# A two-layer graph attention kernel: the second layer's weights prepared in units 2 to 15 and kept in DRAM, and v plain with its bias in the bank in the first and last unit

**Trace summary.** The page is one execution under the profiler, slowest core; times in us unless marked ns, Lnnn a source line. Parts: engine busy times, 40 slices in busy tenths (PEclk is TensorE's granted clock), DMA queues, the critical chain, the costliest instruction groups (busy, mean ns, idle before and its releaser), DMA issues.

```text
span 2354.8 us, 53532 instructions
## 1 busy us (share of the span) xinstructions
PE 2284.6 (97%) x21712; PEld 1814.7 (77%) x21712; DVE 1778.1 (76%) x3320; ACT 921.7 (39%) x1721; POOL 939.0 (40%) x988
## 2 busy tenths in 40 slices
PE   6899999999999999999989999999999999999996
PEld 6678877778877788877776778877778877778874
DVE  8877777777777777776868677777677777777776
ACT  6344344343343343343434334333334333334321
POOL 3343443453443444443354344343344343344320
PEclk9999999999999999999999999999999999999998
DMA  7344433444434444435353454554454544544431
GB/s 222 81 88 104 103 81 92 108 92 103 105 79 95 105 93 103 103 78 122 98 154 96 115 122 115 129 118 112 115 122 115 129 115 115 115 122 115 128 82 60
DMA packets 458391, 255.96 MB, mean 109 GB/s; under 512 B 403616, under 2 KB 407712, under 8 KB 458144
## 3 DMA queue, kind: packets, MB, share of 16 engines
q1 hardware_dynamic: 458144, 252.54, 44.3%
HBM read 104.60 MB, written 50.33 MB: 66 GB/s over the span
## 4 chain that ended last, share of the span: by engine, by line
PE 82%; DVE 11%; issue 3%; ACT 2%; POOL 1%; DMA 1%; SPq 0%; DVEq 0%; ACTq 0%; POOLq 0%
PE ps_a L1715 9%; PE ps_a L1713 9%; PE ps_a L1711 9%; PE ps_b L1715 5%; PE ps_b L1713 5%; PE ps_b L1711 5%; PE ps_a L1725 5%; PE ps_a L1729 4%; PE ps_a L1727 4%; PE ps_d L1715 2%; PE ps_d L1713 2%; PE ps_d L1711 2%; PE ps_b L1727 2%; PE ps_b L1729 2%; PE ps_b L1725 2%
## 5 line engine op out<-in xcount | busy, mean ns | idle before, releaser
L620 POOL TENSOR_TENSOR ring<-xr,ring 128x384 f16<-128x384 f32 x488 | 489.5, 1017 | 695.6 <-ACT ring L786 695.5
L1711 PE MATMUL ps_a<-hop,w_hi 128*128 128x256 f16 x2160 | 588.8, 273 | 4.1 <-issue 2.8
L1715 PE MATMUL ps_a<-hop,w_lo 128*128 128x256 f16 x2160 | 588.8, 273 | 0.0
L1713 PE MATMUL ps_a<-hop,w_hi 128*128 128x256 f16 x2160 | 588.8, 273 | 0.0
L834 ACT ACTIVATE m_hi<-stage 128x512 f16<-128x512 f32 x270 | 169.3, 627 | 380.1 <-DVE stage L1181 219.9
L1193 DVE TENSOR_TENSOR m_lo<-stage,m_hi 128x512 f16<-128x512 f32 x270 | 210.7, 780 | 130.8 <-ACT m_hi L834 130.7
L1711 PE MATMUL ps_b<-hop,w_hi 128*128 128x256 f16 x1080 | 294.4, 273 | 1.0 <-DVE stage L1175 1.0
L1715 PE MATMUL ps_b<-hop,w_lo 128*128 128x256 f16 x1080 | 294.4, 273 | 0.0
L1713 PE MATMUL ps_b<-hop,w_hi 128*128 128x256 f16 x1080 | 294.4, 273 | 0.0
L786 ACT ACTIVATE ring<-xr 128x384 f16<-128x384 f32 x488 | 246.6, 512 | 68.8 <-DMA hop<-ring 57.1
L1711 PEld LDWEIGHTS ps_a<-hop,w_hi 128*128 128x128 f16 x2160 | 211.4, 98 | 40.0 <-issue 3.3
(11 more groups left out here) (350 smaller groups left out, 5451.8 us busy)
## 6 DMA issues: line engine op xcount, KB each, us to landing
h_rows<-z SPq DMA_DIRECT2D x64, 384.0 KB, 3.0
xr<-h_rows SPq DMA_DIRECT2D x64, 384.0 KB, 3.8
xr<-x_rows SPq DMA_DIRECT2D x62, 384.0 KB, 3.9
res<-x_rows SPq DMA_DIRECT2D x62, 384.0 KB, 4.1
out<-z SPq DMA_DIRECT2D x62, 384.0 KB, 2.9
mask<-adj_rows SPq DMA_DIRECT2D x32, 256.0 KB, 2.7
hop<-ring SPq DMA_TRANSPOSE x488, 2.8
hop<-w_chunks SPq DMA_DIRECT2D x20, 384.0 KB, 6.7
```

The source lines that it names most:

```text
L620: nc.gpsimd.tensor_tensor(to[:, 1, :], piece_at(pair_rows(r), i), to[:, 0, :], ALU.subtract).then_inc(s_lo, 1)
L1711: nc.tensor.matmul(to, w_hi[:, w, k, at], h[:, k, :], start=(fresh and oo == 0 and k == 0), stop=False, skip_group_check=True)
L1713: nc.tensor.matmul(to, w_hi[:, w, k, at], h[:, HK + k, :], start=False, stop=False, skip_group_check=True)
L1715: ins = nc.tensor.matmul(to, w_lo[:, w, k, at], h[:, k, :], start=False, stop=(k == HK - 1), skip_group_check=True)
```

**Starting point.**

- median of 3 executions: 2354.24 us (2353.15 to 2358.48)
- profiled execution, own time: 2356.5 us
- its span in the profile: 2354.8 us
- mean granted TensorE clock: 0.993
- TensorE matmul busy: 2284.6 us (97%)
- VectorE busy: 1778.1 us (76%)
- ScalarE busy: 921.7 us (39%)
- GpSimd busy: 939.0 us (40%)
- DMA: 255.96 MB, mean 109 GB/s
- chain that ended last: PE 82%, DVE 11%, issue 3%

**Reference program.**

```python
h = jnp.maximum(_layernorm(x, axis=-1), 0.0)
for l in range(L):                       # L = 2, H = 768
    m_left = jnp.einsum('bsh,oh->bso', h, W_left[l])
    m_right = jnp.einsum('bsh,oh->bso', h, W_right[l])
    u_left = jnp.einsum('bih,bjh->bij', h, m_left) / temper
    u_right = jnp.einsum('bih,bjh->bij', h, m_right) / temper
    u = u_left * adj_tri + u_left * diag_mask + u_right * jnp.swapaxes(adj_tri, 1, 2)
    delta_exp_u = jnp.exp(u) * adj
    attention = delta_exp_u / (jnp.sum(delta_exp_u, axis=2, keepdims=True) + 1e-10)
    h_lin = jnp.einsum('bsh,oh->bso', h, W_lin[l]) + b_lin[l]
    ctx = jnp.matmul(attention, h_lin)
    h = jax.nn.relu(_layer_norm(ctx, ln_a[l], ln_b[l]))
return x + h
```

**Modification.**

1. Unit 16 becomes a fast unit. The second layer's weights come as 14 parts, 256 columns wide, one for each of units 2 to 15: loaded to the tile `res` (free in layer one), split on ScalarE and VectorE in four steps, summed on VectorE, and each split step is stored to DRAM. In units 15 and 16 the finished weights are loaded to their home tiles, one load job for each of the three m jobs and one for v. The exchange is gone.
2. The last unit computes v with eight plain block products. Its B12 block of the weights is loaded and split in that unit.
3. In the first and the last unit one more matmul writes the bias to the bank of a v block ahead of its products; ScalarE and VectorE take the high and low parts of v straight from the bank, with no fp32 copy between.

```diff
         def is_plain(n):
-            return n in (0, NGROUP)
+            return n == 0
+        def has_part(n):
+            return 2 <= n < 2 + PARTS
...
 # sync engine
+            def load_part(n):
+                q = n - 2
...
+                    sp.wait_ge(s_part_lo, 4 * q)
+                width = part_width(q)
+                sp.dma_start(part_raw[:, :, 0:width], w_next[q, :, :, 0:width]).then_inc(s_part_in, 16)
+            def keep_part(n, step):
...
+                sp.wait_ge(s_part_lo, 4 * q + step + 1)
+                for s in range(2):
...
+                    sp.dma_start(to, part_split[:, s, 0:count, 0:width]).then_inc(s_part_out, 16)
+            def load_weights(job):
+                parts = JOB_PARTS * (job + 1) if job < 3 else PARTS
+                sp.wait_ge(s_part_out, 128 * parts)
+                sp.wait_ge(s_p[4], 5 * (NGROUP - 1) + (job + 1 if job < 3 else 5))
+                for s, home in enumerate((w_hi, w_lo) if job < 3 else (wv_hi, wv_lo)):
...
                 if has_next(n):
                     load_rows(n, nl, 1)
+                if has_part(n):
+                    keep_part(n, 1)
                 if has_before(n):
                     store(n - 1, before, 3)
+                if ends:
+                    load_weights(0)
                 if has_next(n):
                     place["pair"] = 1
                     for i in (A11, A12, A21, A22):
                         transpose(n, r + 1, i)
+                if ends:
+                    load_weights(1)
+                if has_part(n):
+                    keep_part(n, 2)
                 if sums:
                     for i in (S2, S3, S1, S4):
                         transpose(n, r + 1, i)
+                if has_part(n):
+                    keep_part(n, 3)
                 if ends:
-                    load_chunk(11)
-                    load_chunk(12)
+                    load_weights(2)
...
 # scalar engine
+            def part_hi(n, step):
...
+                wait(act, s_part_out, 32 * (4 * q + step))
+                blocks, width = PART_STEPS[step], part_width(q)
+                nc.scalar.activation(part_split[:, 0, 0:blocks.stop - blocks.start, 0:width],
+                                     part_raw[:, blocks, 0:width], ACT.Copy, scale=W_SCALE).then_inc(s_part_hi, 1)
+            def bank_v_high(n, par, j, c):
...
+                nc.scalar.activation(v_hi[:, tile, cols], v_bank(n, par, j, c), ACT.Copy, scale=INV
...
 # vector engine
+            def part_lo(n, step):
+                dve.wait_ge(s_part_hi, 4 * q + step + 1)
+                nc.vector.scalar_tensor_tensor(part_split[:, 1, 0:count, 0:width], part_raw[:, blocks, 0:width], W_SCALE,
+                                               part_split[:, 0, 0:count, 0:width], ALU.mult, ALU.subtract
+            def part_sums(n):
+                nc.vector.tensor_tensor(b11, b12_, b11, ALU.subtract).then_inc(s_part_sum, 1)
+                nc.vector.tensor_tensor(b12_, b22, b12_, ALU.subtract).then_inc(s_part_sum, 1)
+                nc.vector.tensor_tensor(b22, b22, b11, ALU.subtract).then_inc(s_part_sum, 1)
+                nc.vector.tensor_tensor(b21, b21, b22, ALU.subtract).then_inc(s_part_sum, 1)
+            def bank_v_low(n, par, j, c):
+                nc.vector.scalar_tensor_tensor(v_lo[:, tile, cols], v_bank(n, par, j, c), INV, v_hi[:, tile, cols],
+                                               ALU.mult, ALU.subtract).then_inc(s_v_lo, 1)
...
                 c11(n, 1)
+                if has_part(n):
+                    part_lo(n, 0)
...
                 c11(n, 2)
+                if has_part(n):
+                    part_lo(n, 1)
                 c21(n, par, 1)
                 m_low(n, par, 1, 21)
+                if has_part(n):
+                    part_sums(n)
...
                 v_u2(n, par, 0)
+                if has_part(n):
+                    part_lo(n, 2)
...
                 v_u2(n, par, 1)
-                exchange(33)
+                if has_part(n):
+                    part_lo(n, 3)
...
 # tensor engine
+            def bias(n, bank, c):
+                nc.tensor.matmul(bank, bias_ones[:], (last_bias if n else first_bias)[:, cols], start=True, stop=False,
...
+            def next_weights_in(n, job):
+                if is_unit(n, NGROUP):
+                    pe.wait_ge(s_home[job], 32)
...
                 m_p5(n, par, 2)
+                if is_unit(n, UNITS - 1):
+                    last_v(n, par, 0, 11, 0)
+                    m_p3(n, par, 2)
+                    last_v(n, par, 0, 11, 1)
+                    m_p4(n, par, 2)
+                    last_block(n, par, 0, 12)
+                    scores(n, par, 2)
+                    last_block(n, par, 0, 21)
+                    sums(n)
+                    last_block(n, par, 0, 22)
+                    last_v(n, par, 1, 11, 0)
+                    return
...
             context(n, 0)
             pe.wait_ge(s_um, n + 1)
-            pe.wait_ge(s_v11, 2 * n + 2)
             context(n, 1)
-            v_p3(n, par, 1)
-            v_p4(n, par, 1)
+            last_v(n, par, 1, 11, 1)
+            last_block(n, par, 1, 12)
+            last_block(n, par, 1, 21)
             pe.wait_ge(s_z1, 4 * n + 1)
             context(n, 2)
-            pe.wait_ge(s_v12, 2 * n + 1)
-            pe.wait_ge(s_v21, 2 * n + 1)
+            last_block(n, par, 1, 22)
             context(n, 3)
```

More of the change, by code:

```diff
@@ L124, in build @@
                + [raw_of(last_res[:, 2 * H * i:2 * H * (i + 1)]) for i in (2, 3)])
-        W_SLOT = (3, 4, 5, 6, 1, 2, 7, 8, 9) + (0, 8, 0, 8, 0, 8, 0, 8, 1)
-        W_TURN = [W_SLOT[:c + 1].count(W_SLOT[c]) for c in range(2 * WCH)]
-        W_BEFORE = [max([b for b in range(c) if W_SLOT[b] == W_SLOT[c]], default=-1) for c in range(2 * WCH)]
+        W_SLOT = (2, 3, 4, 5, 0, 1, 6, 7, 8)
+        res_flat = res[:].rearrange("p a h -> p (a h)")
+        part_raw = res_flat[:, 0:4 * PART].rearrange("p (b f) -> p b f", b=4)
+        part_split = res_flat[:, 4 * PART:].bitcast(F16).rearrange("p (s b f) -> p s b f", s=2, b=2)
+        PART_STEPS = (slice(0, 2), slice(3, 4), slice(0, 2), slice(2, 4))
         mask_flat = mask[:].rearrange("p g r -> p (g r)")
@@ L142, in build @@
         b12 = [t[:].bitcast(F16).rearrange("p (b k c) -> p b k c", b=2, k=HK) for t in (blin_bc, a_bc, b_bc)]
[L143 to L149, removed]
+        b12.append(res_flat.bitcast(F16)[:, 0:2 * HK * HALF].rearrange("p (b k c) -> p b k c", b=2, k=HK))
+        last_raw = last_res[:, 2 * H:2 * H + HK * HALF]
+        last_half = hops[0][:].rearrange("p o k r -> p (o k r)")[:, 4 * H + 2 * HK * HALF:]
+        last_b12 = last_half[:, 0:2 * HK * HALF].rearrange("p (b k c) -> p b k c", b=2, k=HK)
+        last_bias = last_half[:, 2 * HK * HALF:2 * HK * HALF + H]
+        first_bias = res_flat.bitcast(F16)[:, 2 * HK * HALF:2 * HK * HALF + H]
         ps_a = ctx.enter_context(nc.psum_tensor("ps_a", [P, 2, 512], F32))
@@ L214, in build @@
         s_wt = sem("w_sums_done")
-        s_wt_first = sem("first_w_sums_done")
-        s_setup = sem("pool_setup")
+        s_part_in = sem("part_in")
+        s_part_hi = sem("part_hi_done")
+        s_part_lo = sem("part_lo_done")
+        s_part_sum = sem("part_sum_done")
+        s_part_out = sem("part_kept")
+        s_home = [sem(f"next_weights_in{t}") for t in range(4)]
+        s_setup = sem("pool_setup")
+        s_last_w = sem("last_b12_in")
+        s_last_w_hi = sem("last_b12_hi_done")
+        s_last_w_lo = sem("last_b12_lo_done")
+        s_bias_hi = sem("bias_hi_done")
+        s_bias_lo = sem("bias_lo_done")
         s_carrier = sem("sync_carrier")
@@ L226, in build @@
         s_out = [sem(f"rows_stored{t}") for t in range(2)]
-        s_w_in = [sem(f"w_in{t}") for t in range(10)]
-        s_w_in2 = [sem(f"w_in_second{t}") for t in range(10)]
+        s_w_in = [sem(f"w_in{t}") for t in range(9)]
+        s_w_in2 = [sem(f"w_in_second{t}") for t in range(9)]
         s_blin = sem("blin_in")
@@ L346, in build @@
         V_ORDER = ((0, 11), (0, 22), (0, 12), (1, 11), (0, 21), (1, 22), (1, 12), (1, 21))
+        LAST_V_ORDER = tuple((j, c) for j in range(2) for c in (11, 12, 21, 22))
         M_ORDER = (11, 22, 12, 21)
         def v_count(n, j, c):
-            return 8 * n + V_ORDER.index((j, c)) + 1
+            return 8 * n + (LAST_V_ORDER if n == UNITS - 1 else V_ORDER).index((j, c)) + 1
         def m_count(job, c):
@@ L463, in load_res @@
                 c = 4 * (n - NGROUP) + i
-                if is_unit(n, NGROUP) and i < 2:
-                    sp.wait_ge(s_w_lo, w_count(15, 3))
+                if is_unit(n, NGROUP) and i == 0:
+                    sp.wait_ge(s_part_out, 128 * PARTS)
                 if is_unit(n, UNITS - 1) and i >= 2:
@@ L499, in unit @@
                 load_adj(n, layer)
+                if is_unit(n, UNITS - 1):
+                    sp.wait_ge(s_p[4], 5 * n)
+                    for q in range(3 * JOB_PARTS, PARTS):
```

(130 more changed lines are left out.)

535 lines of the change are left out of this document (169 added, 366 removed).

**Estimate beforehand.** It took TensorE as the bound through the units with seven products, and unit 16 as the gap. Terms: -20.5 - 1 - 3 + 3 + 4 = -17.5 us, so 2337 us, range 2323 to 2350 us.

**Effect.** New time over old: 0.9872, so faster.

The changed kernel takes 2326.14 us (median of four, 2324.80 to 2327.21); the kernel before took 2354.48 us (median of four, 2353.15 to 2358.48). The ratio is 0.9872, 95% interval 0.9860 to 0.9884: 28.3 us faster. The forecast was 2337 us with a range of 2323 to 2350.

What follows compares the result with a forecast made beforehand.

Steps and rivals of the forecast that it cites:

- What goes off: The forecast's savings: 20.5 us around unit 16, 1 us in the first unit, 3 us in the last.
- what comes on: The forecast's added costs: 3 us for VectorE operations in units 2 to 15, 4 us of TensorE for home loads.
- The eighth product is worth 8.8 us: Unit 16: removing its eighth product takes away 54 matmuls at 0.11 us and 18 at 0.16 us, 8.8 us.
- 10.2 us of idle time and 1.5 us of clock in unit 16 go: Between 1177 and 1260 us: nearly all idle TensorE, 10.2 us, and about 1.5 us of lost clock disappear.
- The home loads cost 4 us, as transposes wait behind them in the queue: Units 15 and 16: 12.4 MB of kept weights precede transposes in one queue, ScalarE waits; 4 us of TensorE charged.
- 3 us for the parts in units 2 to 15, hidden in VectorE's idle 25%: Units 2 to 15: eight added VectorE operations each, 3.8 us a unit, mostly hidden; 3 us in all.
- 3 us in the last unit, the tail keeps its length: Last unit: sums matmul moves three v passes earlier, the 31 us tail after it stays; 3 us saved.
- 1 us in the first unit: First unit: eight fewer VectorE operations for v, eight more bias matmuls; perhaps 1 us better.

**Why it came out 28 us faster, and where the prediction went wrong.**

The main cause: the preparation of layer two's weights (loads, splits and sums) stood in the path of TensorE where the layers change, and it cost 21.9 us there. With the preparation alone taken out of the kernel before, unit 16 still having eight products, the stretch from unit 13 to unit 17, measured between the matmuls that add up the attention's denominators, fell from 313.3 to 291.4 us. TensorE's idle time in that stretch fell from 17.4 to 1.0 us, and its granted clock was 1.00 throughout instead of 0.98 in the mean.

In the changed kernel the stretch takes 288.5 us, and 282.1 us when the loads that bring the finished weights home are left out. So from 291.4 us another 9.3 us went, 8.6 us of it time in which TensorE worked, and 6.4 us came back: 5.6 us for the home loads, and 0.8 us lost to the parts in unit 15, before the first of these loads was issued. -21.9 - 9.3 + 6.4 = -24.8 us is what the traces before and after differ by there; the three terms are differences of one trace to the next, so they add up by construction, and what shows them is the run behind each.

The forecast was 17.5 us less and 28.3 us came, so 2326 us lies near the fast end of the range, 2323 to 2350 us. What goes off was put some 16 us too low, and what comes on about 4 us too low; that the second made up for a part of the first is luck.

Point by point:

- *The eighth product is worth 8.8 us*: right. In the stretch TensorE worked 290.4 us with the product (and no preparation) and 281.8 us without it (and without home loads), 8.6 us less. Adding the product's matmuls back to the finished kernel costs only 3.9 us, because the rest takes the place of waits that the home loads make. What a part of a change is worth depends on which other waits are still there.
- *10.2 us of idle time and 1.5 us of clock in unit 16 go*: this is the term that was mis-sized, 11.7 us forecast and 21.9 us measured. The mechanism was right, but only the stretch from 1177 to 1260 us was counted, and its clock too low. The kernel before also waited 2.7 us ahead of the scores in unit 15, where the first chunks were split, and 3.5 us in unit 17, most of it at its start. These rows name other tiles ("issue", stage, m_lo) than weights, and yet all but 1.0 us of the idle time went when the preparation went. That they came of engines which run in order, and are late with everything behind the work that was put in, fits this but was not shown apart. The clock: a mean of 0.94 over 72.8 us of busy TensorE is, as an estimate, 4.4 us and not 1.5 us. Idle time and clock make 20.8 of the 21.9 us; where the last microsecond comes from stays open.
- *The home loads cost 4 us, as transposes wait behind them in the queue*: mechanism right, 5.6 us measured. ScalarE waited 9.8 us for one transpose, issued behind the loads of v's weights.
- *3 us for the parts in units 2 to 15, hidden in VectorE's idle 25%*: too little, 4.9 us over units 2 to 13 by the traces and 0.8 us in unit 15. The reason was not idle time used up: VectorE had its 3.8 us a unit free. But one split overlaps GpSimd's sums of h, GpSimd then overlaps more of VectorE's additions, and a chain behind them makes each unit 0.2 to 0.4 us longer. In three of the twelve units it is 1.1 us, as two more VectorE operations took 2.49 instead of 1.74 us there, which also happened once in the kernel before. Without that one split step these twelve units took 846.0 us, against 848.2 to 850.8 us in four runs that have it; without the step at the end of the unit, which the trace's wait seemed to point to, they took 848.4 us.
- *3 us in the last unit, the tail keeps its length*: too little, about 6 us. With v of the last unit put back the kernel took 2334.17 us instead of 2326.14 us, and its trace was 5.9 us longer from the denominators of unit 30 on. These came 3.6 us earlier with the change, as argued, but the tail got shorter as well, by 2.3 us: VectorE turned to the attention's denominators 0.7 us after the start of their matmul instead of 2.6 us, since no v product had to be read out first, and TensorE went over to the context without its wait of 2.2 us. Another 1.9 us between the two traces are a lower clock in that one execution of the kernel before.
- *1 us in the first unit*: nothing. The denominators' matmul of unit 1 starts at 174.1 and 174.6 us in two runs with the old first unit and between 173.9 and 175.7 us in six with the new one.

Over all, in the order of time: -0.2 + 4.9 - 24.8 - 1.4 - 7.8 = -29.3 us of span, of which -1.4 us lie in units that the change doesn't touch.

**What to carry to other kernels.**

Work put into the path of the engine that bounds the kernel can cost more than the waits that name its tiles, here 21.9 us against 9.3 us: to price it, take it out of the kernel whole and measure the stretch, its neighbours included, instead of adding up idle rows. Preparation that a later phase needs can be spread over units in which its engine has room, but the bulk loads that bring it back share the queue with small urgent transfers. Issuing them behind those, or in pieces, is the next thing to try; no run here did. Before an elementwise operation is put into a slot that looks free on VectorE, look at what GpSimd does in that slot.

**What the runs showed of the hardware.**

- A VectorE operation with two SBUF inputs and a GpSimd one slow each other down where they overlap: GpSimd's sum of 128x384 fp32 took 1.45 instead of 1.00 us beside a split of 0.81 us, and two VectorE additions took 1.64 instead of 1.30 us beside another such sum. The Trainium skill, "GPSIMD Engine Reference", section "Specifications", says that GpSimd's SBUF interfaces are shared with VectorE and that instructions of VectorE with two SBUF inputs contend for them; the trace agrees. What surprised was the reach: 0.45 us on GpSimd came back as about 0.3 us of TensorE's time in each unit, some ten VectorE operations later.
- The 16 DMA engines moved 401 GB/s over 15 us while v's weights came from DRAM, and a 2 MB load landed 18.1 us after its issue, while ScalarE waited 9.8 us for one transpose issued behind it, which landed after 10.3 us; the median of the transposes is 2.8 us.
- After a wait of 2.2 us ahead of the last contexts TensorE's granted clock was 0.50 from 2329 to 2331 us in one execution of the kernel before (the lower of its two levels, 1.2 GHz; 0.84 over 10 us). In the run with the old last unit and the rest changed it was 1.00 over those 10 us, after the same wait, and 1.9 us less followed the last sums.
- In unit 16 of the kernel before the granted clock was 0.50 from 1236 to 1241 us, behind 6.2 us without a matmul. Without the preparation TensorE was busy for all 80 us of that unit, and the clock was 1.00.
